# Second experts: the second layer over high and low weight columns side by side, and the third slots of two experts gathered and turned together

## The chip, the cores and the metric

The kernel runs on one NeuronCore of a Trainium2 chip. The metric is the device time of one execution in microseconds (us). Its parts here are TensorE (PE in the profile, with its weight loads as PEld), VectorE (DVE), ScalarE (ACT), GpSimd (POOL) and SyncE (SP).

## The reference

Four blocks in a row work on x (4 x 512 tokens of 256 numbers, 2048 tokens in all): a cross attention, a first mixture of experts, a small local attention, and a second transformer layer that ends in a second mixture of experts. The change touches only this last part, the second experts:

```
T = ln2.shape[0]                                   # 2048 tokens
logits = ln2 @ router_weight.T
probs = softmax(logits); top_p, top_i = top_k(probs, 2)
cap = int(np.ceil(T * TOP_K / E * CAP_FACTOR))     # E = 16, cap = 320 rows per expert
...
buf = buf.at[exp_idx, pos_c].add(ln2[tok] * keep)  # up to 320 tokens for each expert
h1 = gelu(einsum('ech,efh->ecf', buf, moe_w1))     # 256 -> 512
h2 = einsum('ecf,ehf->ech', h1, moe_w2)            # 512 -> 256
out_ent = h2[exp_idx, pos_c] * (gate * keep)
moe_out = zeros((T, H_)).at[tok].add(out_ent)
```

## The kernel before

The kernel is written per engine, with semaphores between the engines. The second experts run last, once the router has given each expert its list of up to 320 tokens (CAP1). These are three slots of rows for each expert (RT1 = 3): two of 128 rows and a third of 64.

To keep the accuracy of float32 with single-pass fp32r matmuls, each operand is cut in two parts: a high part (rounded to fp32r, made by ACT) and a low part (the rest, made by DVE by a subtraction). A product is then three matmuls: high x high, high x low, low x high.

For expert e the steps are:

- **gather** (POOL, `gather_rows`, L1211 to L1217): three indirect DMAs bring 128, 128 and 64 rows from DRAM to `xg2`, which has six buffers. Gathers run two experts ahead. GpSimd issues them in a loop together with the scatters of the results (L1230).
- **turn** (PE, `expert_turn`, L941 to L949): for each of the two halves k of the 256 features, the three slots are transposed into one bank of PSUM (320 columns). That is six transposes for each expert, two of them on 64 rows.
- **turned copies** (ACT L1574, DVE L2239): for each k, ACT writes the high part of the bank to `eT_parts`, and DVE subtracts it from the bank for the low part. This frees the bank.
- **first weights** (ACT `weights_high` L1567, DVE `weights_low` L2232): the high and low parts of w1, 1024 elements in each partition. The semaphore `w1_low` says that both are there.
- **up** (PE, `expert_up`, L951 to L965): 24 matmuls of 320 columns. It waits for the turned copies and for `w1_low`.
- **second weights** (ACT L1582, DVE L2246): the high and low parts of w2. ACT starts it for expert e only when the last unit that uses expert e - 2 is done on PE (`last_down(e - 2)`), since the parts have two buffers.
- **gelu** (ACT L1586 and L1588, DVE L2250): for each of the four chunks f of the 512 hidden features, ACT applies gelu, then copies the high part, and DVE makes the low part.
- **down** (PE, `expert_down`, L967 to L991): in units of 128 rows. The list `down_units` gives each expert two full units (L981: 4 chunks x 3 matmuls of 256 columns). An odd expert has a third unit, in which the last 64 rows of the expert before and its own stand in the two halves of the partitions (L987: 16 plain float32 matmuls of half width).
- **out** (DVE L2261, POOL L1230): DVE copies a unit to `y2` (three buffers), and POOL scatters it to `y_choices` in DRAM.

The order on the engines is written out by hand. PE runs up(e), turn(e + 1), down(e). ACT runs, for each e: the second weights of e, the four gelu chunks of e, the turned copies of e + 1, the first weights of e + 1. DVE runs: second weights low of e, the four h1 low parts of e, the turned low parts of e + 1, the first weights low of e + 1, then the copies of the units of e. SP loads the weights of four experts ahead (L1059, L1060), released by `last_down`.

PSUM is handed out as a ring of eight banks: PE waits before it takes one until its last content was evacuated.

After the last scatter, SP reads `y_choices` back, DVE adds the results to x (L2265, L2266), and SP stores the output.

In the text a phase of e is the time from the start of up(e) to the start of up(e + 1) on PE. An even phase holds up(e) of an even expert, the turn of the odd one after it and two units; an odd phase holds up(e) of an odd expert, the turn of the even one after it, two units and the unit of the two halves.

Of the kernel before, what the change touches and what calls it, by code (L numbers as in the profile page):

```python
# [112 lines left out]
def build(nc, a, out):  # L113
    ctx = ExitStack()
    with ctx:
# [156 lines left out]
        w2_parts = place(at, "w2_parts", [P, 2, 2, FC1 * D], F32R)  # L272
# [234 lines left out]
        for e in range(E):  # L507
            down_units += [(e, [(slice(0, P), e, r * P)]) for r in range(RT1 - 1)]
            if e % 2:
                down_units.append((e, [(slice(0, P // 2), e - 1, (RT1 - 1) * P), (slice(P // 2, P), e, (RT1 - 1) * P)]))  # L510

# [7 lines left out]
        def _(pe):  # L519
# [421 lines left out]
            def expert_turn(e):  # L941
                for k in range(KC):
                    bank = ring.take(pe, ("eT", e, k))
                    for r in range(RT1):
                        s, n = e * RT1 + r, min(P, CAP1 - r * P)
                        if k == 0:
                            pe.wait_ge(gathered2[s % NXG1], 16 * (s // NXG1 + 1))
                        last = pe.transpose(bank[:, r * P:r * P + n], xg2[0:n, s % NXG1, k * P:(k + 1) * P], ident[0:n, 0:n])
# [18 lines left out]
            def expert_down(e):  # L967
# [3 lines left out]
                for j, (at_expert, parts) in enumerate(down_units):  # L971
# [3 lines left out]
                    for f in range(FC1):  # L975
                        if first:
                            pe.wait_ge(h1_low, FC1 * e + f + 1)
                        if len(parts) == 1:
                            on, ex, row0 = parts[0]
                            for hp, wp in ((0, 0), (0, 1), (1, 0)):  # L980
                                last = pe.matmul(bank[:, 0:D], h1_parts[:, e % 2, hp, f, row0:row0 + P],  # L981
                                                 w2_parts[:, e % 2, wp, f * D:(f + 1) * D], start=(f == 0 and hp + wp == 0),
                                                 stop=(f == FC1 - 1 and hp == 1))
                            continue

# [98 lines left out]
        def _(pool):  # L1084
# [126 lines left out]
            def gather_rows(e):  # L1211

                for s in range(e * RT1, (e + 1) * RT1):
                    if s >= NXG1:
                        ring.wait_done(pool, ("eT", (s - NXG1) // RT1, KC - 1))
                    n = min(P, CAP1 - s % RT1 * P)
                    pool.indirect_dma_start(xg2[0:n, s % NXG1, :], None, l_rows,  # L1217
                                            bass.IndirectOffsetOnAxis(ap=source[0:n, s:s + 1], axis=0)).then_inc(gathered2[s % NXG1], 16)
# [15 lines left out]
        def _(act):  # L1234
# [334 lines left out]
            def expert_turned(e):  # L1569
                if e >= 2:  # L1570
                    ring.wait_done(act, ("h1", e - 2, FC1 - 1))
                for k in range(KC):
                    ring.wait_done(act, ("eT", e, k))
                    act.activation(eT_parts[:, e % 2, 0, k, :], ring.bank(("eT", e, k))[:, 0:CAP1], ACT.Copy).then_inc(eT_high, 1)  # L1574
# [749 lines left out]
```

## Time and profile before

| what | value |
|---|---|
| median of 3 runs | 1001.45 us (1000.70 to 1002.17) |
| the profiled execution | 1001.12 us, its span 999.4 us |
| PE busy in the span | 840.0 us (84%), 4098 instructions |
| DVE, ACT, POOL busy | 718.2, 468.9, 317.8 us |
| stage of the second experts | first matmul of up(0) at 832.85 us, last matmul of down(15) at about 974.6 us |
| PE's granted clock | 1.00 in each stretch of [rows 1] |

The span is divided into 40 slices on the profile's page. The second experts take the slices from about 833 us to 975 us, some 142 us of the 999. Before them the cores of the work are the router and the slot lists, after them the read-back and the final sum. Times in all views are counted from the start of the span. Matmuls are pipelined: a matmul's own duration in a view overlaps that of its neighbours, so the time that one costs is read from the distance of starts, or from the chain of waits, which divides the time without overlap.

### The profile page before, as it was taken

To read this page: it belongs to the slowest core of one execution; us is meant where nothing else is said; L and a number is where in the kernel's file an instruction comes from. 1 tells how busy PE (TensorE), PEld (TensorE's weight loads), DVE (VectorE), ACT (ScalarE), POOL (GpSimd) and SP (SyncE) were. 2 spreads that over 40 slices of the span, in tenths; PEclk is the share of its full clock that TensorE was granted. 3 is DMA by queue.
4 is the path that set the end of the run, shared out by engine and by line. 5 is a ranking of instruction groups with operands and counts; after the bars stand their busy time and mean duration, and the time that the engine had idled before them with its cause. 6 is when DMAs were issued, how large, how long until landed. Compare 5 with 4: busy or idle time off the path is not lost.

```text
span 999.4 us, 13075 instructions
## 1 busy us (share of the span) xinstructions
PE 840.0 (84%) x4098; PEld 579.9 (58%) x4098; DVE 718.2 (72%) x1904; ACT 468.9 (47%) x912; POOL 317.8 (32%) x351
## 2 busy tenths in 40 slices
PE   4899999999999999696997679989966517999990
PEld 2653574357435743475876346657654416888880
DVE  5788788898889777765554756667787976676765
ACT  2366456545654666351333234454523305676760
POOL 1100020012001100445552675243441455666640
PEclk9899999999999999977999799999997657999995
DMA  7000000000000000063996720000000412564617
GB/s 251 22 1 22 0 22 22 22 1 22 22 0 1 1 22 1 1 274 97 312 292 133 252 65 22 1 1 22 13 9 0 161 51 59 188 215 162 240 57 262
DMA packets 47923, 82.89 MB, mean 83 GB/s; under 512 B 5776, under 2 KB 36496, under 8 KB 47600
## 3 DMA queue, kind: packets, MB, share of 16 engines
q1 hardware_dynamic: 39664, 60.15, 17.3%
q0 software_dynamic: 7760, 20.85, 7.1%
q10 hardware_dynamic: 432, 1.05, 0.3%
q8 instruction: 35, 0.57, 0.2%
q14 instruction: 32, 0.26, 0.1%
HBM read 60.14 MB, written 21.89 MB: 82 GB/s over the span
## 4 chain that ended last, share of the span: by engine, by line
PE 58%; DVE 27%; ACT 5%; issue 4%; POOL 3%; DMA 2%; DVEq 0%; SPq 0%; ACTq 0%; POOLq 0%
PE acc_psum L597 7%; PE ring_psum L586 5%; PE ring_psum L962 5%; PE ring_psum L555 4%; PE ring_psum L981 3%; PE ring_psum L587 3%; PE ring_psum L540 3%; PE ring_psum L823 2%; PE ring_psum L761 2%; PE acc_psum L761 2%; DVE rden L1734 2%; PE ring_psum L773 2%; DVE psums L1728 2%; PE ring_psum L842 2%; PE ring_psum L617 2%
## 5 line engine op out<-in xcount | busy, mean ns | idle before, releaser
L1728 DVE TENSOR_TENSOR psums<-psums,probs 128x1024 f32<-128x1024 f32 x88 | 107.8, 1225 | 36.2 <-ACT probs L1303 29.8
L1303 ACT ACTIVATE probs<-ring_psum,mbias,rkey 128x512 f32<-128x512 f32 x128 | 92.5, 776 | 60.4 <-PE ring_psum L587 49.4
L597 PE MATMUL acc_psum<-probs,vals 128*64 128x512 f32 x384 | 102.7, 628 | 0.0
L586 PE MATMUL ring_psum<-qhi,kstack 128*128 128x512 f32 x192 | 85.9, 447 | 11.3 <-DVE rden L1734 7.7
L586 PEld LDWEIGHTS ring_psum<-qhi,kstack 128*128 128x128 f32 x192 | 36.6, 191 | 75.9 <-issue 56.8
L1134 POOL TENSOR_SCALAR rowhot<-iota,rrow 128x128 f16<-128x128 f32 x24 | 13.9, 600 | 198.4 <-DVE rtile L1806 198.4
L587 PE MATMUL ring_psum<-qlo,kstack 128*128 128x512 f32 x192 | 76.4, 398 | 0.0
L1158 POOL DMA_INDIRECT xg<-h_rows,source x47 | 44.5, 946 | 37.8 <-PE ring_psum L753 31.7
L1230 POOL DMA_INDIRECT y_choices<-y,y_to x40 | 40.3, 1009 | 48.1 <-DVE y L2261 40.9
L1217 POOL DMA_INDIRECT xg<-l_rows,source x48 | 49.1, 1022 | 17.7 <-issue 7.6
L1303 ACT ACTIVATE probs<-ring_psum,lbias,rkey 128x512 f32<-128x512 f32 x64 | 44.3, 780 | 21.7 <-PE ring_psum L587 11.6
L823 PE MATMUL ring_psum<-ctx_t,uT 128*128 128x512 f32 x108 | 51.2, 614 | 2.8 <-ACT uT L1393 1.6
L1126 POOL TENSOR_TENSOR qdup<-qn,rq 128x1024 f32<-128x1024 f32 x4 | 11.7, 2937 | 126.2 <-DVE rq L1617 126.2
L2250 DVE TENSOR_TENSOR h_parts<-h,h_parts 128x320 fp32r<-128x320 f32 x64 | 31.7, 495 | 23.7 <-ACT h_parts L1588 23.7
L842 PE MATMUL ring_psum<-ctx_n,cprobT 128*128 128x256 f32 x208 | 47.2, 380 | 1.5 <-ACT cprobT L1267 1.5
L540 PE MATMUL ring_psum<-xnT,wkv 128*128 128x512 f32 x96 | 47.5, 640 | 1.0 <-ACT xnT L1248 1.0
L962 PE MATMUL ring_psum<-eT_parts,w_parts 128*128 128x320 f32 x288 | 47.3, 317 | 1.2 <-issue 1.1
L962 PEld LDWEIGHTS ring_psum<-eT_parts,w_parts 128*128 128x128 f32 x288 | 43.6, 192 | 4.2 <-issue 3.0
L555 PE MATMUL ring_psum<-wkv,xnT 128*128 128x256 f32 x192 | 43.4, 379 | 0.0
L597 PEld LDWEIGHTS acc_psum<-probs,vals 128*64 128x64 f32 x384 | 20.7, 137 | 38.7 <-issue 38.7
L842 PEld LDWEIGHTS ring_psum<-ctx_n,cprobT 128*128 128x128 f32 x208 | 38.5, 190 | 6.8 <-ACT cprobT L1267 2.1
L555 PEld LDWEIGHTS ring_psum<-wkv,xnT 128*128 128x128 f32 x192 | 36.5, 190 | 8.4 <-issue 3.8
(393 smaller groups left out, 2002.0 us busy)
## 6 DMA issues: line engine op xcount, KB each, us to landing
w<-in_w SPq DMA_DIRECT2D x32, 512.0 KB, 5.9
y_rows<-ysb SPq DMA_DIRECT2D x47, 128.0 KB, 4.3
ctx_in<-in_ctx SPq DMA_DIRECT2D x8, 512.0 KB, 3.9
e_gu<-in_e_gu SPq DMA_DIRECT2D x1, 4096.0 KB, 13.5
ctx_t<-in_ctxT SPq DMA_DIRECT2D x8, 512.0 KB
ctx_n<-in_ctx SPq DMA_DIRECT2D x8, 512.0 KB
y_choices<-zeros SPq DMA_DIRECT2D x1, 4096.0 KB, 17.1
y_both<-y_choices SPq DMA_DIRECT2D x16, 256.0 KB, 6.2
```

The lines of the kernel that those rows point to most:

```text
L540: last = pe.matmul(bank, wkv[:, k, p * P:(p + 1) * P], xnT[:, g % 2, k, :], start=(k == 0), stop=(k == KC - 1))
L555: last = pe.matmul(bank[:, t * D:(t + 1) * D], xnT[:, g % 2, k, (2 * i + t) * P:(2 * i + t + 1) * P], w[:, k, :], start=(k == 0), stop=(k ...
L586: pe.matmul(bank, kstack[:, hh, j * P:(j + 1) * P], qhi[:, hh, :], start=True, stop=False)
L587: pe.matmul(bank, kstack[:, hh, j * P:(j + 1) * P], qlo[:, hh, :], start=False, stop=True).then_inc(unit_done, 1)
L597: last = pe.matmul(acc_psum[h * DH0:(h + 1) * DH0, m % 2, :], vals[:, j, (2 * p + h) * DH0:(2 * p + h + 1) * DH0], probs[:, n % 3, h, :], ...
L823: last = pe.matmul(bank, uT[:, k, s * P:(s + 1) * P], ctx_t[:, k, s, half * 512:(half + 1) * 512], start=(k == 0), stop=(k == KC - 1))
L842: last = pe.matmul(bank[:, 0:D], cprobT[:, n % 2, t * P:(t + 1) * P], ctx_n[:, n % B, t, :], start=(t == 0), stop=(t == CTB - 1))
L962: last = pe.matmul(bank[:, 0:CAP1], w1_parts[:, e % 2, wp, k * F1 + f * P:k * F1 + (f + 1) * P], eT_parts[:, e % 2, ep, k, :], start=(n == ...
L1158: pool.indirect_dma_start(xg[:, s % NXG, :], None, h_rows, bass.IndirectOffsetOnAxis(ap=source[:, s:s + 1], axis=0)).then_inc(gathered[s % ...
L1217: pool.indirect_dma_start(xg2[0:n, s % NXG1, :], None, l_rows, bass.IndirectOffsetOnAxis(ap=source[0:n, s:s + 1], axis=0)).then_inc(gather ...
L1303: act.activation(probs[:, n % 3, h, :], ring.bank(key), ACT.Exp, bias=lbias[:, :] if j < TB else mbias[:, b, j - TB:j - TB + 1], scale=rke ...
L1728: dve.tensor_tensor(dst, dst, src, ALU.add).then_inc(psums_added, 1)
```

## The change

**The second layer.** `w2_parts` is laid out anew, so that for each chunk f the 256 high and the 256 low columns lie side by side. One matmul of 512 columns multiplies the high part of h1 by both, and its two products land in the two halves of a bank of PSUM. A second one of 256 columns multiplies the low part of h1 by the high columns and is added to the first half. So a full unit is 4 x 2 matmuls in place of 4 x 3. The sum of the two halves is then made by DVE, which had copied the bank: a reduce over pairs that lie 256 elements apart. The unit of the two halves is as before.

**The third slots.** The 64 rows of the third slot of an even expert and those of the odd expert after it are gathered by one indirect DMA of 128 rows, with the even expert. For this the list `source` of the even expert's third column gets the other's entries in its upper 64 partitions (one more small copy on DVE). An even expert is turned in six transposes of 128 rows, its bank then holding 384 columns, 64 of them for the odd expert; an odd one in four. ACT and DVE copy the additional 64 columns into the buffer of the odd expert in an instruction of their own, and for an odd expert they copy 256 columns in place of 320.

```diff
--- before.py
+++ after.py
@@ -269,7 +269,7 @@
 
         at = [work_at]
         w1_parts = place(at, "w1_parts", [P, 2, 2, KC * F1], F32R)
-        w2_parts = place(at, "w2_parts", [P, 2, 2, FC1 * D], F32R)
+        w2_parts = place(at, "w2_parts", [P, 2, FC1, 2, D], F32R)
         h1_parts = place(at, "h1_parts", [P, 2, 2, FC1, CAP1], F32R)
         eT_parts = place(at, "eT_parts", [P, 2, 2, KC, CAP1], F32R)
         at = [hT_at]
@@ -509,6 +509,17 @@
             if e % 2:
                 down_units.append((e, [(slice(0, P // 2), e - 1, (RT1 - 1) * P), (slice(P // 2, P), e, (RT1 - 1) * P)]))
 
+        HALF = P // 2
+        gathers = []
+        for e in range(E):
+            gathers += [(e, e * RT1 + r) for r in range(RT1 - 1)]
+            if e % 2 == 0:
+                gathers.append((e, e * RT1 + RT1 - 1))
+
+        def gathers_of(e):
+
+            return [q for q, (by, _) in enumerate(gathers) if by == e]
+
         def last_down(e):
 
             return max(j for j, (_, parts) in enumerate(down_units) if e in [p[1] for p in parts])
@@ -941,11 +952,10 @@
             def expert_turn(e):
                 for k in range(KC):
                     bank = ring.take(pe, ("eT", e, k))
-                    for r in range(RT1):
-                        s, n = e * RT1 + r, min(P, CAP1 - r * P)
+                    for r, q in enumerate(gathers_of(e)):
                         if k == 0:
-                            pe.wait_ge(gathered2[s % NXG1], 16 * (s // NXG1 + 1))
-                        last = pe.transpose(bank[:, r * P:r * P + n], xg2[0:n, s % NXG1, k * P:(k + 1) * P], ident[0:n, 0:n])
+                            pe.wait_ge(gathered2[q % NXG1], 16 * (q // NXG1 + 1))
+                        last = pe.transpose(bank[:, r * P:(r + 1) * P], xg2[:, q % NXG1, k * P:(k + 1) * P], ident[:, :])
                     last.then_inc(unit_done, 1)
 
             def expert_up(e):
@@ -975,14 +985,18 @@
                     for f in range(FC1):
                         if first:
                             pe.wait_ge(h1_low, FC1 * e + f + 1)
+
                         if len(parts) == 1:
                             on, ex, row0 = parts[0]
-                            for hp, wp in ((0, 0), (0, 1), (1, 0)):
-                                last = pe.matmul(bank[:, 0:D], h1_parts[:, e % 2, hp, f, row0:row0 + P],
-                                                 w2_parts[:, e % 2, wp, f * D:(f + 1) * D], start=(f == 0 and hp + wp == 0),
-                                                 stop=(f == FC1 - 1 and hp == 1))
+                            for part in ((0, 1) if f == 0 else (1, 0)):
+                                lhsT = h1_parts[:, e % 2, part, f, row0:row0 + P]
+                                if part == 0:
+                                    last = pe.matmul(bank[:, 0:2 * D], lhsT, w2_parts[:, e % 2, f, :, :].rearrange("p w d -> p (w d)"),
+                                                     start=(f == 0), stop=(f == FC1 - 1), skip_group_check=True)
+                                else:
+                                    last = pe.matmul(bank[:, 0:D], lhsT, w2_parts[:, e % 2, f, 0, :],
+                                                     start=False, stop=False, skip_group_check=True)
                             continue
-
                         for on, ex, row0 in parts:
                             last = pe.matmul(bank[on, 0:D], h1[:, ex % 2, f, row0:row0 + on.stop - on.start], w2[:, ex % NW, f, :],
                                              start=(f == 0), stop=(f == FC1 - 1), skip_group_check=True)
@@ -1210,12 +1224,12 @@
 
             def gather_rows(e):
 
-                for s in range(e * RT1, (e + 1) * RT1):
-                    if s >= NXG1:
-                        ring.wait_done(pool, ("eT", (s - NXG1) // RT1, KC - 1))
-                    n = min(P, CAP1 - s % RT1 * P)
-                    pool.indirect_dma_start(xg2[0:n, s % NXG1, :], None, l_rows,
-                                            bass.IndirectOffsetOnAxis(ap=source[0:n, s:s + 1], axis=0)).then_inc(gathered2[s % NXG1], 16)
+                for q in gathers_of(e):
+                    if q >= NXG1:
+                        ring.wait_done(pool, ("eT", gathers[q - NXG1][0], KC - 1))
+                    s = gathers[q][1]
+                    pool.indirect_dma_start(xg2[:, q % NXG1, :], None, l_rows,
+                                            bass.IndirectOffsetOnAxis(ap=source[:, s:s + 1], axis=0)).then_inc(gathered2[q % NXG1], 16)
 
             for e in range(GATHER_AHEAD):
                 gather_rows(e)
@@ -1571,7 +1585,12 @@
                     ring.wait_done(act, ("h1", e - 2, FC1 - 1))
                 for k in range(KC):
                     ring.wait_done(act, ("eT", e, k))
-                    act.activation(eT_parts[:, e % 2, 0, k, :], ring.bank(("eT", e, k))[:, 0:CAP1], ACT.Copy).then_inc(eT_high, 1)
+                    bank = ring.bank(("eT", e, k))
+                    if e % 2 == 0:
+                        act.activation(eT_parts[:, 0, 0, k, :], bank[:, 0:CAP1], ACT.Copy)
+                        act.activation(eT_parts[:, 1, 0, k, CAP1 - HALF:], bank[:, CAP1:CAP1 + HALF], ACT.Copy).then_inc(eT_high, 1)
+                    else:
+                        act.activation(eT_parts[:, 1, 0, k, 0:CAP1 - HALF], bank[:, 0:CAP1 - HALF], ACT.Copy).then_inc(eT_high, 1)
 
             weights_high(0)
             expert_turned(0)
@@ -1579,7 +1598,7 @@
 
                 if e >= 2:
                     ring.wait_done(act, ("h2", last_down(e - 2)))
-                act.activation(w2_parts[:, e % 2, 0, :], w2[:, e % NW, :, :].rearrange("p f d -> p (f d)"), ACT.Copy).then_inc(w2_high, 1)
+                act.activation(w2_parts[:, e % 2, :, 0, :], w2[:, e % NW, :, :], ACT.Copy).then_inc(w2_high, 1)
                 for j in range(FC1):
                     key = ("h1", e, j)
                     ring.wait_done(act, key)
@@ -2212,6 +2231,9 @@
 
             link(dve.tensor_scalar(source[:, 0:NSLOT1], token, -1.0, 0.0, ALU.add, ALU.max))
 
+            pair = source[:, 0:NSLOT1].rearrange("p (e a r) -> p e a r", a=2, r=RT1)[:, :, :, RT1 - 1]
+            link(dve.tensor_copy(pair[HALF:P, :, 0], pair[0:HALF, :, 1]))
+
             dve.tensor_copy(eslot[:, 0:1], source[:, 0:1]).then_inc(slots2_ready, 1)
 
 
@@ -2236,15 +2258,21 @@
                 for k in range(KC):
                     key = ("eT", e, k)
                     dve.wait_ge(eT_high, KC * e + k + 1)
-                    dve.tensor_tensor(eT_parts[:, e % 2, 1, k, :], ring.bank(key)[:, 0:CAP1], eT_parts[:, e % 2, 0, k, :],
-                                      ALU.subtract).then_inc(ring.evacuated(key), 1)
+                    bank = ring.bank(key)
+                    if e % 2 == 0:
+                        dve.tensor_tensor(eT_parts[:, 0, 1, k, :], bank[:, 0:CAP1], eT_parts[:, 0, 0, k, :], ALU.subtract)
+                        dve.tensor_tensor(eT_parts[:, 1, 1, k, CAP1 - HALF:], bank[:, CAP1:CAP1 + HALF], eT_parts[:, 1, 0, k, CAP1 - HALF:],
+                                          ALU.subtract).then_inc(ring.evacuated(key), 1)
+                    else:
+                        dve.tensor_tensor(eT_parts[:, 1, 1, k, 0:CAP1 - HALF], bank[:, 0:CAP1 - HALF],
+                                          eT_parts[:, 1, 0, k, 0:CAP1 - HALF], ALU.subtract).then_inc(ring.evacuated(key), 1)
 
             weights_low(0)
             expert_turned(0)
             for e in range(E):
                 dve.wait_ge(w2_high, e + 1)
-                dve.tensor_tensor(w2_parts[:, e % 2, 1, :], w2[:, e % NW, :, :].rearrange("p f d -> p (f d)"),
-                                  w2_parts[:, e % 2, 0, :], ALU.subtract).then_inc(w2_low, 1)
+                dve.tensor_tensor(w2_parts[:, e % 2, :, 1, :], w2[:, e % NW, :, :],
+                                  w2_parts[:, e % 2, :, 0, :], ALU.subtract).then_inc(w2_low, 1)
                 for j in range(FC1):
                     dve.wait_ge(h1_high, FC1 * e + j + 1)
                     dve.tensor_tensor(h1_parts[:, e % 2, 1, j, :], h1[:, e % 2, j, :], h1_parts[:, e % 2, 0, j, :],
@@ -2258,7 +2286,11 @@
                         if j >= 3:
                             dve.wait_ge(y2_scattered[j % 3], 16 * (j // 3))
                         ring.wait_done(dve, key)
-                        dve.tensor_copy(y2[:, j % 3, :], ring.bank(key)[:, 0:D]).then_inc(ring.evacuated(key), 1)
+                        if len(parts) == 1:
+                            last = dve.tensor_reduce(y2[:, j % 3, :], ring.bank(key).rearrange("p (w d) -> p d w", w=2), AX.X, ALU.add)
+                        else:
+                            last = dve.tensor_copy(y2[:, j % 3, :], ring.bank(key)[:, 0:D])
+                        last.then_inc(ring.evacuated(key), 1)
             dve.wait_ge(x3_done, TB)
             for t in range(NT):
                 dve.wait_ge(y_both_loaded[t], 16)
```

## Rows read from the trace of the kernel before

**Rows 1.** Windows (start:end length; PE, PEld, DVE, ACT, POOL busy (x); clock; DMA): even, odd phase.
```profile
887.78:895.61 7.83, 7.79 (x55) 7.13 (x55) 5.82 (x10) 7.07 (x13) 5.59 (x5) 1.00 0.92 343
895.61:905.30 9.69, 9.69 (x71) 8.26 (x71) 6.45 (x12) 5.05 (x11) 6.03 (x7) 1.00 0.25 76
```

**Rows 2.** Chain of waits (start us, us, what), experts 8 and 9, and up(12).
```profile
887.78 3.72 PE ring_psum L962 x24
891.50 1.00 PE ring_psum L948 x6
892.50 3.07 PE acc_psum L981 x24
...
903.43 1.88 PE ring_psum L987 x16
...
922.79 3.72 PE ring_psum L962 x24
```

**Rows 3.** Timeline (start us, us, engine line op out<-in, idle before), even phase of expert 14.
```profile
957.64 2.02 PE L962 MATMUL ring_psum<-eT_parts,w_parts 128*128 128x320 f32 x12
957.76 1.06 ACT L1582 ACTIVATE w_parts<-w 128x1024 fp32r<-128x1024 f32 x1 [3.41 <-PE ring_psum L987]
...
961.58 0.41 PEld L948 LDWEIGHTS ring_psum<-ident,xg 64*128 64x128 f32 x3 [0.17 <-issue]
...
962.31 0.75 ACT L1574 ACTIVATE eT_parts<-ring_psum 128x320 fp32r<-128x320 f32 x2
...
962.95 1.06 ACT L1567 ACTIVATE w_parts<-w 128x1024 fp32r<-128x1024 f32 x1
...
964.04 1.23 DVE L2232 TENSOR_TENSOR w_parts<-w,w_parts 128x1024 fp32r<-128x1024 f32 x1 [0.31 <-ACT w_parts L1567]
965.18 0.42 DVE L2261 COPY y<-ring_psum 128x256 f32<-128x256 f32 x1
...
965.48 0.39 PE L962 MATMUL ring_psum<-eT_parts,w_parts 128*128 128x320 f32 x1
```

**Rows 4.** Chain of waits: eight transposes of 128 rows in a row, the stage before.
```profile
715.73 0.87 PE ring_psum L793 x8
```

**Rows 5.** Timeline of PE: fp32r matmuls of 512 columns, first and last of four intervals.
```profile
61.03 0.40 PE L587 MATMUL ring_psum<-qlo,kstack 128*128 128x512 f32 x1
...
61.96 0.39 PE L587 MATMUL ring_psum<-qlo,kstack 128*128 128x512 f32 x1
```

**Rows 6.** Groups by shape (line engine op, shapes xcount, busy us, mean ns, idle before).
```profile
L1959 DVE TENSOR_REDUCE cmax<-ring_psum 128x1 f32<-128x512 f32 x27 | 18.2, 688 | 19.4 <-PE ring_psum L823 19.3
L2261 DVE COPY y<-ring_psum 128x256 f32<-128x256 f32 x30 | 12.6, 422 | 10.6 <-PE ring_psum L987 8.8 <-PE ring_psum L981 1.8
L1734 DVE RECIPROCAL rden<-ring_psum 128x512 f32<-128x512 f32 x8 | 26.8, 3354 | 1.2 <-PE ring_psum L607 1.2
L1316 ACT ACTIVATE rexp<-ring_psum 128x64 f32<-128x64 f32 x3 | 0.7, 224 | 3.3 <-PE ring_psum L635 3.3
L1588 ACT ACTIVATE h_parts<-h 128x320 fp32r<-128x320 f32 x64 | 30.2, 471 | 2.0
L2250 DVE TENSOR_TENSOR h_parts<-h,h_parts 128x320 fp32r<-128x320 f32 x64 | 31.7, 495 | 23.7 <-ACT h_parts L1588 23.7
```

**Rows 7.** Timeline, odd phase of expert 9 (starts 895.61): DVE's low weights.
```profile
901.98 1.22 DVE L2232 TENSOR_TENSOR w_parts<-w,w_parts 128x1024 fp32r<-128x1024 f32 x1 [0.31 <-ACT w_parts L1567]
```

**Rows 8.** Timeline of POOL: third gather of the even phase that starts at 922.79.
```profile
928.28 0.90 POOL L1217 DMA_INDIRECT xg<-l_rows,source  x1 [0.30 <-issue]
```

**Rows 9.** Chain of waits at the start of the stage.
```profile
823.68 0.20 DVE source L2213
...
823.90 0.16 DVE eslot L2215
...
832.85 1.94 PE ring_psum L962 x6
```

**Rows 10.** Timeline of PE: the last expert, after DVE's last low part.
```profile
970.79 2.04 PE L981 MATMUL ring_psum<-w_parts,h_parts 128*128 128x256 f32 x15 [0.26 <-DVE h_parts L2250]
```

## Prediction

> **What bounds the kernel now.** I read the page first: its slices and its list of groups put the edited lines (L948, L981, L1574, L1582, L2239, L2246, L2261) into the last stage, from up(0) at 832.85 us [rows 9] to the last unit. Whatever the change does must show in these 140 us and in the few before them. Next the chain of waits [rows 2]: through a pair of phases it stays on PE and has no gap that counts. An even phase is 3.72 (up) + 1.00 (turn) + 3.07 (down) = 7.79, an odd one has the unit of the two halves besides, 9.67. PE bounds the stage.
>
> Third, who is next. The windows [rows 1] show that ACT is busy 7.07 of the 7.83 us of an even phase, but only 5.05 of 9.69 in an odd one. The timeline of an even phase [rows 3] shows why that matters. ACT can start w2's high part only when the unit of the two halves is done (957.76, after a wait of 3.41), then works without a break: weights, four gelus and copies, the turned copies (962.31), w1's high part (962.95). DVE follows with w1's low part (964.04 + 1.23 = 965.27), and PE starts up(15) at 965.48. So this second chain ends 0.21 us ahead of PE's own. In an odd phase DVE's same step ends at 901.98 + 1.22 = 903.20 [rows 7], and PE needs it at 905.30 [rows 1]: 2.1 us of room. The question is therefore what PE saves in each kind of phase, and how much of it the ACT chain lets through in the even ones.
>
> **Part 1: the second layer on PE.** 24 matmuls take 3.07 us [rows 2], so 0.128 for one of 256 columns. The trace has fp32r matmuls of 512 columns too: four intervals from 61.03 to 61.96, so 0.233 each [rows 5]. Twice the columns cost 0.105 more, so each instruction carries some 0.023 beyond its columns. A unit's chunk falls from 3 x 0.128 = 0.384 to 0.233 + 0.128 = 0.361. With 8 chunks in a phase: 0.18 us saved, down is then 2.89. From both sides: nothing, if a mix of widths paces otherwise than each alone, and 8 x 0.128 = 1.0, if an instruction cost the same whatever its width, which the two rows exclude. I take 0.18. The Trainium skill (TensorE: Matmul & The Clock Gate, "Back-to-back issue gap") gives 2.5 ns per matmul beyond its columns at full clock. By that a phase would save 8 x 0.0025 = 0.02 instead; the rows differ, and I go by them.
>
> **Part 2: the turn on PE.** Six transposes take 1.00 [rows 2], 0.167 each, while eight on 128 rows take 0.87 [rows 4], 0.109 each. The loads tell why: ahead of a load for 64 rows the load queue idles 0.17 [rows 3], twice in a turn. Without these two, 0.66 is left, which is six times 0.109: the 64-row tile costs a stop, and its fewer columns save nothing. After the change all are of 128 rows: 6 x 0.109 = 0.65 for an even expert, 4 x 0.109 = 0.44 for an odd one. Saved: 0.35 in odd phases, 0.56 in even ones. Bounds: no stop removed gives 6 and 4 x 0.167, so 0 and 0.33; I take the row of like transposes.
>
> **What passes.** Odd phase: 0.35 + 0.18 = 0.53 on PE. ACT's turned copies now have two more instructions of 64 columns; ACT's nearest is 224 ns [rows 6], DVE's no longer, so w1's low part comes at most 0.45 later, inside the 2.1 of room less the 0.53. All 0.53 passes. Even phase: PE would save 0.56 + 0.18 = 0.74, but up waits for the ACT chain. That shrinks only by the turned copies, 256 columns in place of 320: ACT needs 471 ns for 320 [rows 6] and 1.06 us for 1024 [rows 3], so 0.84 ns a column, 2 x 64 of them 0.11 us. w1's low part ends at 965.16 instead of 965.27; PE follows a low part of DVE by 0.05 to 0.1. So up starts at 965.24, 0.24 earlier than 965.48, and PE idles 0.5 us ahead of it. W2's high part is now written in four strided pieces, and it stands on this chain; I take it at no more than before (bounds 0 and, if writing in pieces doubled it, 1.06 more).
>
> **DVE, POOL, DMA.** The reduce reads 512 columns for 256. DVE's reduce over 512 of a bank takes 688 ns, the copy of 256 takes 422 [rows 6]: 0.27 more, twice a phase. It stands behind w1's low part, so only w2's and h1's low parts of the next expert can be late. DVE starts the copies 0.3 us ahead of up [rows 3]; two reduces 1.38, w2 1.23 and four low parts 4 x 0.495 [rows 6] end at 4.29 us after up's start. Down of an odd phase needs the fourth at 3.72 + 0.65 + 3 x 0.361 = 5.45. Covered by 1.1 us. POOL issues 40 gathers in place of 48, each about 1 us, so it has more room. The third gather of an even phase is issued 928.28 - 922.79 = 5.5 us after up [rows 2, 8]; the later reduces and the shorter odd phase put it at about 6.8, landing 3.2 later (the page's list of DMA issues) at 10.0, and the turn needs it at 7.55 + 3.72 = 11.3. SP moves the same bytes of weights.
>
> **Start and end.** The additional copy in the slot list is one more linked step on DVE, 0.22 as its neighbours [rows 9]. The third gather has 128 rows, and ACT's and DVE's small copies stand bare once: 0.1 to 0.3 together, less what the turn saves there. I take 0.35 lost in all. At the end PE starts the last 15 matmuls at 970.79 after DVE's last low part [rows 10]; the next unit's four chunks and one more give 5 x 0.023 = 0.11.
>
> **The sum.** Eight even phases x 0.24 = 1.92; seven odd ones with a turn x 0.53 = 3.71; the last one 0.11; the start -0.35. Together 5.4 us. The profiled execution took 1001.12, so 995.7; it stands 0.33 below the median of 1001.45, so the median should be 996.0.
>
> **Rivals.**
>
> *A. The savings on PE don't add up as priced* (a mix of 512 and 256 columns paces like before, or the turn's stops have another cause). If full transposes cost 0.167 in this place: odd phases give 0 + 0.18, even ones still 0.24 (0.33 + 0.18 is over it). 1.92 + 7 x 0.18 + 0.11 - 0.35 = 2.9 saved: 998.5. If only the matmuls give nothing, 7 x 0.18 + 0.11 less: 997.4. Against it: [rows 4, 5].
>
> *B. The ACT chain gives way*, because PE's earlier turn or an earlier start lets it end sooner. Then even phases give 0.74: 8 x 0.50 = 4.0 more, 992.0. Against it: ACT's chain starts at the end of the unit of the two halves and has no idle time that an earlier PE could remove [rows 3].
>
> *C. The reduce is slow* and DVE becomes the bound: the other side. It reads pairs 1 KB apart in PSUM, and no row here shows such a read on DVE. With D for its duration, the fourth low part comes at 2.9 + 2D after up, and is needed at 5.45: from D = 1.27 on it costs 2 (D - 1.27) in each of eight odd phases. The gain is gone at D = 1.27 + 5.4 / 16 = 1.6. At three times the plain reduce, D = 2.06, the cost is 12.6, net 7.2 slower: 1008.7. The row nearest in form says 0.69, DVE's slowest pass over 512 columns of a bank 3.35 [rows 6]; I take the near one. The Trainium skill (SBUF - State Buffer, "Door 1: The DMA port swizzle") says that PSUM has 8-byte lines and that patterns which aren't contiguous are slow there. It names matmuls and gives no price; no run here shows it yet. By that page rival C would be the likely one, and I hold that against its chance.
>
> [...]
>
> **How the numbers follow.** Forecast as summed, with its own spread 994.2 to 997.8: 0.70. A 0.10, B 0.04, C 0.08, D 0.08. The range goes from 993.8 (the forecast with the clock's step in its favour and 0.5 us more) to 999.3 (both halves of A, with D's small terms), which leaves out B and C and little of the others. A measurement of this kernel can tell about 0.2% (2 us) from no change, so faster means under 999.45: the forecast, B, and nearly all of A and D, 0.87. Within 0.2%: 0.06. Slower: most of C, 0.07.
>
> **What would show it.** Right: the chain has L948 at 0.65 and 0.44, L981 and its successor at 2.89 for 16 matmuls; even phases of about 7.55 us, with ACT's first weights and DVE's low weights on the chain and PE idle 0.5 us before up of odd experts; odd phases of about 9.2, all PE; the reduce at 0.69 in the groups; up(0) about 0.3 us later. Wrong: L948 near 1.0 (A), even phases near 7.1 (B), DVE h1 low parts as what PE waits for in odd phases (C), PE waiting for the gathers or W2's high part over 1.1 us (D).

## The result and the profile after

The changed kernel takes 997.4 us (median of 16 runs) against 1002.51 for the kernel before on the same chips: a ratio of 0.9948, interval 0.9933 to 0.9964, so by the ratio 5.2 us less (3.6 to 6.7). A second comparison later gave 0.9966 (0.9946 to 0.9986), 3.4 us less (1.4 to 5.4). The forecast was 5.4 us less, from 1001.45 to 996.0 us.

The page of the kernel after, whose span was 999.4 us before:

```profile
span 993.4 us, 12812 instructions
PE 829.9 (84%) x3954; PEld 568.1 (57%) x3954; DVE 726.3 (73%) x1921; ACT 470.7 (47%) x928; POOL 319.0 (32%) x343
```

These spans differ by 6.0 us, and not all of it is the change's. The matmuls that sum the slot lists, ahead of every edited instruction, start at 821.65 us in the profile before and at 819.88 after (timelines of PE, before and after):

```profile
821.65 1.44 PE L739 MATMUL ring_psum<-tilehot,rowhot 128*128 128x48 f16 x32 [14.28 <-issue]
```
```profile
819.88 1.44 PE L750 MATMUL ring_psum<-tilehot,rowhot 128*128 128x48 f16 x32 [14.30 <-issue]
...
831.32 1.94 PE L972 MATMUL ring_psum<-eT_parts,w_parts 128*128 128x320 f32 x6 [1.34 <-DVE eT_parts L2264]
```

That 1.8 us is one execution against another. From there to up(0) it is 11.20 us before (832.85 [rows 9]) and 11.44 after; from up(0) to up(15) 132.63 before and 128.23 after (959.55 - 831.32); from up(15) to the end of the span 33.9 in both. The change itself moves the profile by 4.2 us, which lies in both intervals. This distance, phase by phase, is the sharper measure, and I use it below.

One pair of phases after, experts 12 and 13, from the timeline of all engines; it answers to [rows 3]:

```profile
918.09 3.79 PE L972 MATMUL ring_psum<-eT_parts,w_parts 128*128 128x320 f32 x24
918.21 1.06 ACT L1601 ACTIVATE w_parts<-w 128x1024 fp32r<-128x1024 f32 x1 [2.70 <-PE ring_psum L1001]
...
922.76 0.64 ACT L1593 ACTIVATE eT_parts<-acc_psum 128x256 fp32r<-128x256 f32 x2
...
923.29 1.06 ACT L1581 ACTIVATE w_parts<-w 128x1024 fp32r<-128x1024 f32 x1
...
924.38 1.23 DVE L2254 TENSOR_TENSOR w_parts<-w,w_parts 128x1024 fp32r<-128x1024 f32 x1 [0.33 <-ACT w_parts L1581]
...
925.82 3.76 PE L972 MATMUL ring_psum<-eT_parts,w_parts 128*128 128x320 f32 x24 [0.37 <-issue]
...
929.42 0.91 PE L958 MATMUL acc_psum<-ident,xg 128*128 128x128 f32 x6
...
933.08 1.95 PE L1001 MATMUL ring_psum<-w,h 128*64 128x256 f32 x16
...
934.95 2.32 PE L972 MATMUL ring_psum<-eT_parts,w_parts 128*128 128x320 f32 x14
```

The even phase is 925.82 - 918.09 = 7.73 (7.84 to 7.89 before), the odd one 934.95 - 925.82 = 9.13 (9.62 before). As forecast, PE now idles ahead of up in an even phase. The view gives 0.37 us of idle time; by starts it is 0.53, since the last matmul of down starts at 925.06, 0.76 ahead of up, and where nothing is waited for up follows such a matmul after 0.23 (e9 below). What PE waits for is the chain ScalarE, VectorE, w1's low part. That part ends at 924.38 + 1.23 = 925.61, and up starts 0.21 later.

The kernel before has this distance too, also in an even phase in which VectorE took 1.29 us for the part and not 1.23 (timeline):

```profile
894.11 1.29 DVE L2232 TENSOR_TENSOR w_parts<-w,w_parts 128x1024 fp32r<-128x1024 f32 x1 [0.31 <-ACT w_parts L1567]
...
895.61 0.39 PE L962 MATMUL ring_psum<-eT_parts,w_parts 128*128 128x320 f32 x1
```

This phase, from 887.72 to 895.61, is the one of 7.89; those in which the part took 1.23 are 7.84 to 7.87. In all eight even phases before, up of the odd expert starts 0.21 to 0.25 after w1's low part, and in all eight after, 0.21 to 0.24. So the even phases already followed this chain before the change. The 0.21 that the prediction takes for room is the time by which PE follows the part.

The reduce and the copies, groups by shape of the stage after, beside [rows 6]:

```profile
L2290 DVE TENSOR_REDUCE y<-ring_psum 128x256 f32<-128x512 f32 x24 | 15.6, 683 | 1.5 <-PE ring_psum L994 1.5
L1601 ACT ACTIVATE w_parts<-w 128x1024 fp32r<-128x1024 f32 x15 | 15.9, 1058 | 18.9 <-PE ring_psum L1001 13.4 <-PE acc_psum L1001 5.5
L1593 ACT ACTIVATE eT_parts<-ring_psum 128x256 fp32r<-128x256 f32 x12 | 3.9, 371 | 0.0
L1591 ACT ACTIVATE eT_parts<-ring_psum 128x64 fp32r<-128x64 f32 x10 | 2.3, 225 | 0.0
L2264 DVE TENSOR_TENSOR eT_parts<-ring_psum,eT_parts 128x64 fp32r<-128x64 f32 x10 | 2.2, 215 | 0.0
```

The reduce over pairs 256 elements apart takes 683 ns, the plain one 688; w2's high part in four pieces takes 1058 ns, in one piece 1059.

### The profile page after: what moved, and what is told of

Read it like the earlier page. It is cut to its first block, busy times and chain, and to the rows that moved or that the text cites. A ratio compares the mean times of both kernels' runs of the same rounds, so it can differ in the third digit from the quotient of the medians.

```text
span 993.4 us, 12812 instructions
## 1 busy us (share of the span) xinstructions
PE 829.9 (84%) x3954; PEld 568.1 (57%) x3954; DVE 726.3 (73%) x1921; ACT 470.7 (47%) x928; POOL 319.0 (32%) x343
## 4 chain that ended last, share of the span: by engine, by line
PE 53%; DVE 28%; ACT 8%; issue 4%; POOL 3%; DMA 2%; DVEq 0%; SPq 0%; ACTq 0%; POOLq 0%
PE acc_psum L608 7%; PE ring_psum L597 5%; PE ring_psum L566 4%; PE ring_psum L598 3%; PE ring_psum L551 3%; PE ring_psum L834 3%; PE ring_psum L972 2%; PE ring_psum L772 2%; PE acc_psum L772 2%; DVE rden L1753 2%; PE ring_psum L784 2%; DVE psums L1747 2%; PE ring_psum L853 2%; PE ring_psum L994 2%; PE ring_psum L628 2%
## 5 line engine op out<-in xcount | busy, mean ns | idle before, releaser
L1244 POOL DMA_INDIRECT y_choices<-y,y_to x40 | 42.3, 1058 | 46.1 <-DVE y L2290 37.0
L551 PE MATMUL ring_psum<-xnT,wkv 128*128 128x512 f32 x96 | 49.6, 665 | 1.0 <-ACT xnT L1262 1.0
```

The source lines that it names most:

```text
L551: last = pe.matmul(bank, wkv[:, k, p * P:(p + 1) * P], xnT[:, g % 2, k, :], start=(k == 0), stop=(k == KC - 1))
```

## The experiments

In each run the starts of up are read off PE's timeline. The first phase is left out of the sum, since PE's clock rises somewhere in it (it took 10.3 us before, 9.0 to 10.4 in the runs, with the rise 4.1 us after up(0) in the shortest, e9, and 6.1 in the longest, e4); the other 14 are seven even and seven odd ones.

| kernel | even | odd | sum of 14 | against before | ratio (95%) |
|---|---|---|---|---|---|
| before | 7.84 to 7.89 | 9.61 to 9.63 | 122.33 | | |
| changed | 7.73 to 7.76 | 9.13, one 9.23 | 118.18 | -4.15 | 0.9948 (0.9933 to 0.9964) |
| changed, again | 7.73 | 9.14, one 9.73 | 118.67 | -3.66 | 0.9966 (0.9946 to 0.9986) |
| e1, layer alone | 7.90, one 7.84 | 9.56 | 122.18 | -0.15 | 0.9997 (0.9983 to 1.0010) |
| e2, slots alone | 7.73 | 9.18 | 118.40 | -3.93 | 0.9968 (0.9953 to 0.9984) |
| e3, full turns | 7.83 to 7.93 | 9.18 | 119.54 | -2.79 | 0.9984 (0.9958 to 1.0009) |
| e4, three reduces | 7.73 | 10.50 to 10.71 | 128.38 | +6.05 | one run, 1016.06 us |
| e5, order of waits | 7.66 | 9.13, one 9.33 | 117.75 | -4.58 | 0.9974 (0.9954 to 0.9993) |
| e6, w1 ahead | 7.20 | 9.06, also 9.20, 9.32, 10.00 | 115.12 | -7.21 | 0.9945 (0.9923 to 0.9968) |
| e9, and gathers first | 7.20 | 9.06 | 113.77 | -8.56 | 0.9921 (0.9886 to 0.9956) |
| e10, all three | 7.20 | 9.06, one 9.23 | 113.95 | -8.38 | 0.9910 (0.9888 to 0.9932) |
| e11, e9 with three matmuls | 7.24 | 9.11, one 9.17 | 114.52 | -7.81 | 0.9916 (0.9894 to 0.9938) |

All these changes but e4 are below 1% of the kernel's time. The intervals of e1 and e3 include a ratio of 1, so what these two show is shown by their phases alone.

**The changed kernel again.**

> The changed kernel unedited, on the same chip, as the measure for the others: even phases 7.73, odd ones 9.14, up(15) 128.2 us after up(0); 4.2 to 5.4 us faster than before. Theory A + B of the parts: e1 and e2 together give it (0.6 + 3.7 = 4.3).

One odd phase took 9.73 in place of 9.14. The chain of waits names it, the gather of a third slot:

```profile
857.59 5.71 DMA xg<-l_rows,source
863.30 0.04 issue
863.34 0.66 PE ring_psum L958 x4
```

The third gather of an even phase landed 5.7 us after its issue, where the median of this run's list of DMA issues is 3.4. The turn needs it 4.9 us after its issue (in the pair above it is issued at 924.52 and the turn starts at 929.42). In all other phases the gathers were in time. So a late gather exists, in one phase of fourteen.

**e1: the second layer alone**, on the kernel before.

The main lines; w2's parts are laid out as in the change.

```diff
-for hp, wp in ((0, 0), (0, 1), (1, 0)):
+for part in ((0, 1) if f == 0 else (1, 0)):
...
-dve.tensor_copy(y2[:, j % 3, :], ring.bank(key)[:, 0:D]).then_inc(ring.evacuated(key), 1)
+if len(parts) == 1:
+    last = dve.tensor_reduce(y2[:, j % 3, :], ring.bank(key).rearrange("p (w d) -> p d w", w=2), AX.X, ALU.add)
```

> The kernel before with the second layer's edit alone: w2 parts side by side, 8 matmuls in a full unit, the reduce on VectorE; slots, gathers and turns as before. Phases before: even 7.85 us, odd 9.62 us between starts of up. Theory A (each fp32r instruction carries 0.023 us beyond its columns, as the prediction priced it): odd phases 0.18 shorter, 9.44; even ones held by ScalarE's and VectorE's chain to w1's low part, 7.8. In all 1.3 us faster. Theory B (read off the starts in the changed kernel: a pair of 512 and 256 columns takes 0.35 us, three of 256 take 0.36; the prediction's 0.128 held the stops at both ends of a down): odd phases 0.07 to 0.1 shorter, 9.53 to 9.55, in all 0.5 to 0.8 us faster, which cannot be told from no change. Rival C (the reduce costs on the path): odd phases longer than 9.62.

Odd phases fell by 0.06 to 9.56; even ones did not fall, since the chain to w1's low part holds them (where they are 7.90 VectorE took 1.29 us for that part, and 1.23 where the phase is 7.84; why was not looked for). Theory A, the prediction's price, does not hold. Theory B is near, with 0.06 for its 0.07 to 0.1: a full unit's chunk costs 0.35 against 0.36. The starts in the changed kernel show the pair (timeline of PE, matmuls one by one):

```profile
930.63 0.39 PE L994 MATMUL ring_psum<-w_parts,h_parts 128*128 128x512 f32 x1
...
930.86 0.28 PE L997 MATMUL ring_psum<-w_parts,h_parts 128*128 128x256 f32 x1
...
930.98 0.40 PE L994 MATMUL ring_psum<-w_parts,h_parts 128*128 128x512 f32 x1
```

0.23 from the 512 to the 256, 0.12 from that to the next 512. In the kernel before, the 24 matmuls of 256 start 0.12 apart. The first distance is 0.22, and the one from the last to what follows is 0.21 in an odd phase and at least 0.26 in an even one, where PE waits for w1's low part. My 0.128 had shared these ends out over the 24. By the starts, two instructions of 256 cost 2 x 0.120 = 0.240 and one of 512 0.233 [rows 5], so an instruction less saves 0.007, and eight of them the 0.06 that e1 shows.

**e2: the third slots alone.** The changed kernel, the layer's lines put back.

```diff
-for part in ((0, 1) if f == 0 else (1, 0)):
+for hp, wp in ((0, 0), (0, 1), (1, 0)):
...
```

> The changed kernel with the second layer put back to three matmuls of 256 columns and the plain copy; only the third slots of two experts are gathered and turned together. If the turn is what pays: odd phases 0.42 shorter than before, 9.20, even ones 0.12 shorter, 7.73, since w1's low part still ends them (it comes 0.11 earlier with 256 columns of turned copies in place of 320); up(0) 0.24 later against the slot sums. In all some 3.7 us faster. If instead the layer paid the larger part: odd phases at 9.4 or above and under 2 us in all.

7.73 and 9.18: as expected. The slots give 3.93 us of the 14 phases, the layer 0.15, together 4.08; the changed kernel has 4.15. The parts add up, and nearly all is the slots.

**e3: the turn on 128 rows, nothing shared.**

```diff
-s, n = e * RT1 + r, min(P, CAP1 - r * P)
+s, n = e * RT1 + r, P
...
-n = min(P, CAP1 - s % RT1 * P)
+n = P
```

> The kernel before with one difference: the third slot of each expert is gathered with 128 rows (the upper 64 are rows that nobody uses) and transposed on 128 rows, and the first 320 columns of the bank are used as before. ScalarE and VectorE do the same work as before, GpSimd the same number of gathers. It tells the stop around a 64-row transpose from the number of transposes and from the smaller copies. Theory: the stop is the cost; a turn of six falls from 1.08 to 0.66 between the start of the first transpose and the first matmul of down; odd phases 9.2. Even phases stay at 7.84, because w1's low part ends at the same 7.63 after the start of up as before. In all 2.9 us faster for 7 odd phases, less 0.1 at the start. Rival: rows cost, not stops; then turns of 128 rows are no shorter and the time is that of before or above.

Odd phases are 9.18, 0.44 less, with the same number of transposes on more rows. The chain of waits:

```profile
904.86 0.74 PE ring_psum L962 x5
905.59 0.33 PE ring_psum L948 x3
905.92 0.33 PE acc_psum L948 x3
906.25 1.53 PE acc_psum L981 x12
907.78 1.43 PE ring_psum L981 x12
909.21 0.52 issue
909.73 3.76 PE ring_psum L962 x24
```

Six transposes take 0.66 in place of 1.00 [rows 2], and down 1.53 + 1.43 = 2.96 in place of 3.07. The stop around a load of 64 rows is the cost, not rows and not the count. And even phases did not get shorter, 7.83 to 7.93: PE ends down at 909.21 and waits 0.52. All that PE saves in an even phase comes back as a wait, as it must if the chain held these phases before. The 0.12 that the changed kernel does gain there comes from the smaller turned copies, for which 0.11 had been worked out.

**e4: the reduce made three times.**

```diff
+for _ in range(2):
+    link(dve.tensor_reduce(spare[:, :], ring.bank(key).rearrange("p (w d) -> p d w", w=2), AX.X, ALU.add))
 last = dve.tensor_reduce(y2[:, j % 3, :], ring.bank(key).rearrange("p (w d) -> p d w", w=2), AX.X, ALU.add)
```

> The changed kernel, in which VectorE sums each full unit three times, one after the other, the first two into a spare tile. It sets the price of rival C, a slow reduce. By the prediction's formula (cost 2 (D - 1.27) in each of eight odd phases, D about 2.1) odd phases grow by 1.6 us to 10.8, 13 us in all. By the changed kernel's trace even phases have their own limit: the reduces start 1.2 us before up, w2's and h1's low parts follow, so their fourth is late from D = 1.5 on, and VectorE, busy 13.1 of 16.9 us in a pair, would have 18.8: then a pair takes 18.8 or more, 15 us in all or more. If the reduce had no part in the path, phases stay at 7.73 and 9.14.

Odd phases grew by 1.5 us to 10.6, close to the 1.6 of the prediction's formula; even ones stayed at 7.73. But in these 14 phases VectorE is busy 125.6 of 128.4 us, so it bounds the pair, which takes 18.35, near the 18.8 of my second expectation. That the formula's 1.6 was met does not show that its path is the right one. The waits of this kernel:

```profile
PEld ring_psum L995 <- DVE w_parts L2275: 7.9, 9, 2.0
PE ring_psum L995 <- DVE h_parts L2279: 6.0, 9, 1.8
PEld ring_psum L959 <- DMA xg<-l_rows,source: 6.1, 7, 1.5
```

PE waits for w2's and h1's low parts, as rival C said, but nearly as much for the gathers: these stand on GpSimd's queue behind scatters that wait for the reduces. A slow reduce would have been paid at two places. Where the reduce takes 0.68, the odd phases show neither.

**e5: the order of PE's waits ahead of up.**

```diff
+pe.wait_ge(w_loaded[e % NW], 32 * (e // NW + 1))
 for k in range(KC):
     ring.wait_evacuated(pe, ("eT", e, k))
-pe.wait_ge(w1_low, e + 1)
-pe.wait_ge(w_loaded[e % NW], 32 * (e // NW + 1))
 for f in range(FC1):
     bank = ring.take(pe, ("h1", e, f))
+    if f == 0:
+        pe.wait_ge(w1_low, e + 1)
```

> The changed kernel with another order of TensorE's waits ahead of up: the wait for the weights' DMA and that for the first bank stand ahead of the wait for w1's low part, not behind it. In the changed kernel w1's low part ends 7.52 after the start of an even phase, but the next up starts at 7.73. Theory: the 0.2 us go into the waits queued behind this one on TensorE; with them ahead, up starts 0.05 after the low part, as down does behind h1's: even phases 7.58, 1.2 us less in all. Rival: it is the time from VectorE's last write to TensorE's first matmul and no order changes it: 7.73 stays.

Even phases are 7.66, 0.07 less, half of the 0.15 that the theory said. The low part ends 0.15 ahead of up, not 0.05:

```profile
911.21 1.22 DVE L2255 TENSOR_TENSOR w_parts<-w,w_parts 128x1024 fp32r<-128x1024 f32 x1 [0.34 <-ACT w_parts L1582]
...
912.58 3.75 PE L973 MATMUL ring_psum<-eT_parts,w_parts 128*128 128x320 f32 x24 [0.31 <-DVE w_parts L2255]
```

So 0.07 of the 0.21 is the two waits that stood behind; for the other 0.14 to 0.15 no run names a cause.

**e6: w1's parts of odd experts one phase earlier.**

```diff
 if e + 1 < E:
     expert_turned(e + 1)
+if e % 2 and e + 1 < E:
     weights_high(e + 1)
+    weights_high(e + 2)
```

The same on VectorE, with `weights_low(e + 2)` behind the units of e; `weights_high(1)` and `weights_low(1)` at the start. ScalarE's wait ahead of w1's high part, for h1 of the expert that used the buffer, is left out, since by then it has made that gelu itself.

> The changed kernel with w1's high and low parts of odd experts made one phase earlier: ScalarE makes those of experts e + 1 and e + 2 together at the end of an odd phase e, where it has idle time, and VectorE the low part of e + 2 behind the units of e. It takes the chain that holds even phases away. Theory (the chain, not TensorE, ends even phases): they fall from 7.73 to TensorE's own 3.76 + 0.44 + 2.9 = 7.1, odd ones stay 9.14, 5 us less in all than the changed kernel. Rival 1: TensorE needs 7.7 itself; then nothing changes. Rival 2: the gathers of the third slots come late (in one run of the changed kernel one landed 5.7 us after its issue and TensorE waited 0.6 us for it), so odd phases grow by 0.6 or more in some places and part of the gain is lost.

Even phases fell from 7.73 to 7.20: the chain to w1's low part was what held them, by just the 0.53 read off the starts above. Most odd phases are 9.06, 0.07 under the 9.14 expected, for which no cause was looked for. But three are 9.20, 9.32 and 10.00, and the chain shows rival 2 for the longest:

```profile
923.38 4.90 DMA xg<-l_rows,source
928.28 0.04 issue
928.33 0.66 PE acc_psum L958 x4
```

PE idled 0.83 us there, in the phase that took 10.00. This gather was issued 0.2 us ahead of up and 3.7 ahead of the turn (923.38 to 927.11), where the changed kernel has 4.9: the shorter even phases had used up part of the gathers' lead.

**e9: and the gathers ahead of the scatters.**

```diff
-for e in range(GATHER_AHEAD):
+for e in range(GATHER_AHEAD + 1):
     gather_rows(e)
...
-if e + GATHER_AHEAD < E:
-    gather_rows(e + GATHER_AHEAD)
+if e + GATHER_AHEAD + 1 < E:
+    gather_rows(e + GATHER_AHEAD + 1)
```

> As e6, and GpSimd issues the gathers of expert e + 3 ahead of the scatters of e, one expert earlier than in the changed kernel, in the same six buffers. If in e6 odd phases wait for gathers, they are back at 9.14 here and the whole is 5 us under the changed kernel; if they did not, this run equals e6. Against it: scatters come up to 4 us later, and VectorE's reduce waits for the scatter three units before; then units would be evacuated late and TensorE would wait for banks.

All phases are 7.20 and 9.06, and in the stage PE waits for no gather. The fourteen take 4.4 us less than in the changed kernel, 8.6 less than before. An even phase now ends differently again (chain of waits):

```profile
888.33 1.06 ACT w_parts L1600
...
892.50 0.48 ACT h_parts L1606
892.98 0.02 issue
893.01 0.50 DVE h_parts L2280
893.51 0.04 issue
893.55 0.39 PE acc_psum L997
```

ScalarE's own run from the unit of the two halves through w2's high part and the four gelus is what down waits for. That is why the phase is 7.20 and not the 7.1 of PE alone. The feared wait exists but costs no phase: VectorE waits 5.4 us in all for scatters.

**e10: e9 with e5's order of waits.**

> e9 (w1's parts of odd experts ahead, gathers ahead of the scatters) with the order of waits of e5 as well: the fastest version that the runs point to. e9's phases are 7.20 and 9.05, 122.8 us from up(0) to up(15), 9.9 less than before. TensorE no longer waits for w1's low part, so the order of waits should give nothing: 7.20 and 9.05 again, and a ratio to before of 0.990 to 0.992.

0.9910 of the time before (0.9888 to 0.9932), 9 us less, phases as in e9. In the fourteen phases it takes 4.2 us less than the changed kernel. The two ratios come from separate comparisons, and their intervals just miss each other (up to 0.9932, and from 0.9933 on). That it beats e9 is not shown.

**e11: e9 with three matmuls of 256 columns.**

> e9 with the second layer put back to three matmuls of 256 columns and the plain copy. It asks what the side-by-side layer is worth where TensorE bounds both kinds of phase. By the prediction's price (0.023 us for each instruction saved, 8 in a phase) phases are 0.18 longer than in e9: 7.38 and 9.23. By the changed kernel's starts and e1 (0.06 in an odd phase) they are 0.05 to 0.07 longer: 7.26 and 9.11, 0.9 us in all, which the times cannot tell from nothing. Rival: VectorE's shorter copies let something else go faster and it equals e9.

7.24 and 9.11: the layer is worth 0.04 to 0.05 a phase, in even ones too where w1's low part does not hold them, 0.75 in the 14. The times (0.9916 against 0.9921) do not tell it from nothing.

This run also shows how up follows a down of 256 columns when PE waits for nothing (timeline of PE):

```profile
893.06 0.28 PE L992 MATMUL acc_psum<-w_parts,h_parts 128*128 128x256 f32 x1
893.18 0.46 PE L972 MATMUL ring_psum<-eT_parts,w_parts 128*128 128x320 f32 x2
```

It follows after 0.12. In the even phases of the kernel before it was 0.26 to 0.32, so PE stood at least 0.14 us there, waiting for w1's low part.

## Why the prediction was right

- **What bounds, and what passes.** PE bounds odd phases, the chain of ScalarE and VectorE even ones. e3 (PE saves, even phases stay) and e6 (chain moved, even phases fall 0.53) show it. Rival B, every saving on PE passes, was wrong in the kernel as changed: it needs e6's edit. But the prediction has PE bound even phases before the change as well, with 0.21 us of room ahead of the chain [rows 3], and there was no such room.
- **Odd phases**, 0.53 forecast, 0.48 measured. The size of both terms was off, in opposite ways: the turn saved 0.44 (e3, and e2 the same), not 0.35, and the layer 0.06 (e1), not 0.18. The step of the layer that failed is the 0.128 for one matmul, 3.07 / 24: it held two longer distances at the ends of a down, so the difference of 0.023 from [rows 5] was not all the instruction's; by starts it is 0.007. This was half of rival A. By the 2.5 ns that the Trainium skill (TensorE: Matmul & The Clock Gate, "Back-to-back issue gap") gives for a matmul beyond its columns, a phase would have saved 0.02, by estimate: the measured 0.06 is nearer to the page than to my price. The turn's 0.35 was too small because part of its stop stands in the chain's next piece: in e3's odd phases the six transposes fall by 0.33 to 0.66, and the 24 matmuls of down, which are the same, by 0.12 from 3.07 to 2.95. The 0.12 is also part of what made the 0.128 too large.
- **Even phases**, 0.24 forecast, 0.12 measured. W1's low part ended 7.52 after up, exactly as worked out (965.16 - 957.64). The step that failed is what comes behind it, "PE follows a low part by 0.05 to 0.1", and with it the room: PE followed by 0.21, after the change and before it alike. The 0.24 was 0.11 from the copies and 0.13 of a room that was not there, and the 0.11 is what passed. My row was down behind h1's low part, a wait with nothing queued behind it; e5 shows that 0.07 of the 0.21 is such queue, the rest is open.
- **Start and end**: 0.35 lost forecast, 0.24 measured (11.20 to 11.44). At the end 0.11 was forecast and 0.02 measured: the last four matmuls of down(15) start 8.63 after up(15) before and 8.61 after, with the layer's price again as the reason. The first phase gave 0.25 for the 0.24 forecast, but not by that term alone: the granted clock rose from 0.50 to 1.00 5.6 us after up(0) before and 5.2 after.
- **The sum** by phases is 4.15 + 0.25 - 0.24 + 0.02 = 4.2 us, against 5.4. The measured 5.2 has 1.6 to each side, so that it met the forecast this closely is chance; 4.2 is what the profile supports.
- **The range.** Its lower end, 993.8, lies 2.2 us under the forecast, 0.5 of it named and so 1.7 for a step of the clock. No run shows that term; what the runs show is a first phase of 9.0 to 10.4 us. Its upper end was added up wrongly: both halves of A, at the prices given, come to 999.9 and not 999.3.
- **Rival C** fell: 683 ns. The Trainium skill (SBUF - State Buffer, "Door 1: The DMA port swizzle") has patterns in PSUM that aren't contiguous slow; it says this of matmuls, and for VectorE's float32 reduce with 1 KB between the two elements the trace shows no cost at all. Where its cost would begin was not tried: e4 is one point, far above it.
- **Rival D** hardly showed: w2's high part in pieces cost nothing (1058 against 1059 ns); a late gather cost 0.1 in one phase of one profile and 0.6 in another. The third gather was issued 6.4 us after up (924.52 - 918.09), near the 6.8 forecast. Too small was the landing, 3.2, the median over all gathers: in the even phases it is longer, as shown below.

## What to carry to other kernels

When the busiest engine gets faster, look for the chain that ends next in each kind of iteration, and give the saving only where the room is. A short distance between the end of that chain and the next start isn't room until you know by how much the engine follows when it does wait: if the distance is the same in every iteration, suspect the wait itself. Then see whether the chain has steps that can be moved into an engine's idle time (here ScalarE waited 2.7 us in each pair and could make w1's parts there). Price an instruction by the distance of two neighbouring starts inside a run of its kind, not by a total divided by the count. A transpose on 64 rows between ones on 128 costs a stop on each side: filling the tile with another's rows, or even with rows that nobody uses (e3), is cheaper than leaving it small.

## What the runs showed of the hardware

- The 64-row tile: starts in the turn before are 0.11 apart between two 128-row transposes of a bank and 0.20 to 0.21 on either side of a 64-row one. Without the two of a turn an odd phase is 0.44 us shorter (e3). The Trainium skill (TensorEngine Tiling (Array Packing), "Key Properties") says that changing the tiling mode drains TensorE; the trace agrees.
- How long an indirect gather takes to land depends on its place. In the kernel before, the three of an even phase, issued from 855.2 to 858.3 just behind four loads of 512 KB of weights (852.9 to 854.2), landed 3.8 to 6.0 us after their issue, and the three of the odd phase after it (863.6 to 866.2) 2.7 to 3.0. In the changed kernel three such gathers (854.1 to 856.9) took 5.2 to 6.7. The median over a run, 3.0 to 3.8, hides it. That the loads delayed them was not tried. It matters where the lead is under that: the third gather of an even phase has 4.9 us in the changed kernel and 3.7 in e6.
- VectorE reads PSUM with a stride of 1 KB at the rate of contiguous elements: 683 ns for 512 summed in pairs (after), 688 for the maximum over 512 contiguous ones [rows 6].
